# Another order of the PSUM fills and another place for a layer norm in a cross-attention + FFN kernel

### Which function is being tuned?

```python
# x, ctx: (32, 64, 512) f32; 16 heads, dk = 8, M = 4 channels per head
def attn(q, k, v):                      # q = layernorm(x), k = v = ctx
    qh, kh, vh = proj(q, Wq, bq), proj(k, Wk, bk), proj(v, Wv, bv)      # (b, h, s, dk, M)
    qh, kh, vh = (t + 0.1 * amp * einsum('bhsdi,hij->bhsdj', t, interference) for t in (qh, kh, vh))
    scores = einsum('bhqdm,bhkdm->bhqkm', qh, kh) / sqrt(dk)
    weights = softmax(scores, axis=3)
    out = einsum('bhqkm,bhkdm->bhqdm', weights, vh)
    return out.reshape(b, s, 512) @ Wo.T + bo
x = x + attn(layernorm(x), ctx, ctx)
h = layernorm(x)
scores = h @ gate_w.T + gate_b                          # 4 ranks: 8, 16, 32, 64
sel = argmax(softmax(scores))                           # top 1, its weight is 1
y = x + h @ W.T + b + (h @ A[:r].T @ B[:, :r].T for the rank r of sel)
```

### What was edited?

The fills of the six usual groups get another order in SLOTS (the slots of group 0 and of the last group stay). The norm of x for group g + 1, done in units 0 and 1 of group g, is done for group g + 2 in units 6 and 7 of group g instead; group 0 does both. The scaling step of the second norm moves from unit 4 to unit 3. In units whose slot B holds a c, x, h, f or W fill, VectorE empties slot B before the norms and masks, not after. The routing after xa becomes a step of its own: behind out_norm if xa is in slot A, behind the fills of slot B if it is there.

```diff
-    SLOTS = ((("o0",), ("v1",), ("c0", "c1"), ("x0", "x1"), ("q1",), ("h0", "h1"), ("k3", "xt"), ("f2",)),
-             (("v0",), ("o1",), ("k0", "k1"), ("q0",), ("k2",), ("xa",), ("f0", "f1"), ("f3",)))
+    SLOTS = ((("o0",), ("v1",), ("k0", "x0"), ("q0",), ("q1",), ("xa",), ("xt", "f0"), ("f2",)),
+             (("v0",), ("c0", "c1", "o1"), ("x1", "k1"), ("k2",), ("h0", "h1"), ("k3",), ("f1",), ("f3",)))
...
-                    dve.wait_ge(bank_drained[bank], it.drained(name))
-                    route(g - 1)
...
+            def routing(it):
+
+                dve.wait_ge(bank_drained[it.bank("xa")], it.drained("xa"))
+                route(it.g - 1)
...
-                if u == 0:
+                if it is ZERO and u == 0:
                     dve.wait_ge(x_loaded, (g + 2) * 16)
                     ln_stats(0, g + 1, x_sb)
-                elif u == 1:
+                elif it is ZERO and u == 1:
                     ln_rstd(0, g + 1)
-                    for name in it.slots[1][u]:
-                        do_fill(it, name)
                     dve.wait_ge(fill_done, it.done(it.names[0]))
                     ln_apply(0, g + 1, x_sb, xn)
...
                 elif u == 3 and it.post:
                     ln_rstd(1, g - 1)
-                elif u == 4 and it.post:
                     dve.wait_ge(fill_done, it.done("x1"))
                     ln_apply(1, g - 1, x1, hn)
+                elif u == 6 and g + 2 < NG:
+                    dve.wait_ge(x_loaded, (g + 3) * 16)
+                    ln_stats(0, g + 2, x_sb)
+                elif u == 7 and g + 2 < NG:
+                    ln_rstd(0, g + 2)
+                    dve.wait_ge(fill_done, it.done("h1" if it.post else "x1"))
+                    ln_apply(0, g + 2, x_sb, xn)
...
-                    norms(it, u)
-                    masks(it, u)
-                    if not (u == 1 and it.prep):
-                        for name in it.slots[1][u]:
-                            do_fill(it, name)
+                    if "xa" in it.slots[0][u]:
+                        routing(it)
+                    urgent = it is not FINAL and any(name[0] in "cxhfW" for name in it.slots[1][u])
+                    if not urgent:
+                        norms(it, u)
+                        masks(it, u)
+                    for name in it.slots[1][u]:
+                        do_fill(it, name)
+                    if "xa" in it.slots[1][u]:
+                        routing(it)
+                    if urgent:
+                        norms(it, u)
+                        masks(it, u)
```

More of the change, by code:

```diff
@@ L884, in _ @@
                 do_fill(AFTER, name)
+                if name == "xa":
+                    routing(AFTER)
             dve.wait_ge(y_begun, NG)
```

### Where does the old version spend its time?

One profiled execution on the slowest core, in us unless ns is written; L12 is line 12 of the kernel. 1 busy time (PEld: TensorE's weight loads), 2 busy tenths in 40 slices (PEclk: granted clock), 3 DMA queues, 4 the chain that ended last, 5 costly groups with the idle time before them and its releaser, 6 DMA issues.

```text
span 627.3 us, 15937 instructions
## 1 busy us (share of the span) xinstructions
PE 530.2 (85%) x7010; PEld 455.0 (73%) x7010; DVE 487.6 (78%) x1130; ACT 156.6 (25%) x292; POOL 146.4 (23%) x115
## 2 busy tenths in 40 slices
PE   4677889779899789979899689979898889778966
PEld 4666688558887688858887588768786788657846
DVE  4945977798768978797879977797969977788753
ACT  2521234113310341113311241113312231212110
POOL 0505111333030603042020703051111503050010
PEclk9967899899899899999899999989999899996996
DMA  6710010001000100010000200020000000000000
GB/s 218 245 67 1 2 57 14 2 34 36 2 35 2 68 2 2 36 35 35 3 34 2 69 3 1 36 68 3 2 34 1 3 2 1 36 2 1 2 34 33
DMA packets 12635, 19.76 MB, mean 32 GB/s; under 512 B 3540, under 2 KB 3540, under 8 KB 12568
## 3 DMA queue, kind: packets, MB, share of 16 engines
q1 hardware_dynamic: 9928, 13.52, 6.4%
q10 hardware_dynamic: 2640, 5.24, 2.5%
HBM read 14.57 MB, written 4.19 MB: 30 GB/s over the span
## 4 chain that ended last, share of the span: by engine, by line
PE 52%; DVE 39%; issue 3%; DMA 3%; ACT 2%; POOL 0%; SPq 0%; ACTq 0%; DVEq 0%; POOLq 0%
PE fill L946 26%; PE s_exp L1107 6%; DVE top L855 5%; DVE v_blk L706 4%; DVE rden L798 4%; PE o_ps L1048 4%; DVE xn L610 3%; PE fill L1016 3%; DVE qk_masked L692 3%; PE o_ps L1055 3%; DVE shift L868 2%; PE fill L957 2%; DVE st L578 2%; DMA hT_xbo<-in_L_xattn_Wo_dram 2%; PE s_exp L1104 2%
## 5 line engine op out<-in xcount | busy, mean ns | idle before, releaser
L556 ACT ACTIVATE prob<-s_exp 128x1024 f32<-128x1024 f32 x64 | 65.6, 1026 | 267.5 <-PE s_exp L1107 267.5
L417 POOL TENSOR_TENSOR k_top<-qk,chan_mask 128x1024 fp32r<-128x1024 f32 x32 | 62.1, 1942 | 228.3 <-ACT qk L500 174.8
L855 DVE TENSOR_REDUCE top<-s_max 128x16 f32<-128x1024 f32 x64 | 78.2, 1222 | 24.7 <-PE s_max L1070 24.1
L1107 PE MATMUL s_exp<-qk_masked 64*128 64x128 f32 x1024 | 76.9, 289 | 0.0
L455 POOL TENSOR_TENSOR x_y<-x_y,bf_row 128x512 f32<-128x512 f32 x16 | 22.2, 1410 | 210.2 <-DVE x_y L766 189.0
L1107 PEld LDWEIGHTS s_exp<-qk_masked 64*128 64x128 f32 x1024 | 67.2, 197 | 0.0
L798 DVE RECIPROCAL rden<-o_ps 128x128 f32<-128x128 f32 x64 | 61.3, 958 | 3.7 <-PE o_ps L1055 1.7
L500 ACT ACTIVATE qk<-fill,bqk 128x256 f32<-128x256 f32 x64 | 28.6, 472 | 126.2 <-PE fill L946 126.2
L864 DVE TENSOR_SCALAR shift<-turn 128x128 bf16<-128x128 f32 x64 | 18.4, 288 | 40.2 <-PE turn L1086 39.7
L692 DVE TENSOR_TENSOR qk_masked<-qk,chan_mask 128x1024 f32<-128x1024 f32 x32 | 40.2, 1257 | 12.0 <-ACT qk L500 12.0
L946 PE MATMUL fill<-cT_hi,wT_k_hi 128*128 128x256 f32 x128 | 42.5, 332 | 7.6 <-DVE cT_lo L657 7.6
(11 more groups left out here) (171 smaller groups left out, 1292.5 us busy)
## 6 DMA issues: line engine op xcount, KB each, us to landing
x_in<-in_x_dram SPq DMA_DIRECT2D x8, 512.0 KB, 3.9
c_in<-in_ctx_dram SPq DMA_DIRECT2D x8, 512.0 KB, 3.9
out_dram<-x_y SPq DMA_DIRECT2D x7, 512.0 KB, 2.8
qk<-in_L_xattn_Wk_dram ACTq DMA_DIRECT2D x1, 1024.0 KB, 5.5
qk_masked<-in_L_xattn_Wq_dram ACTq DMA_DIRECT2D x1, 1024.0 KB, 6.3
v_blk<-in_L_xattn_Wv_dram ACTq DMA_DIRECT2D x1, 1024.0 KB, 9.0
hT_xbo<-in_L_xattn_Wo_dram ACTq DMA_DIRECT2D x1, 1024.0 KB, 12.7
x_y<-in_L_ffn_W_dram ACTq DMA_DIRECT2D x1, 1024.0 KB, 15.4
```

The source lines that it names most:

```text
L417: nc.gpsimd.tensor_tensor(k_top[b % 2][:], k_sb[par][:, :, toks].unsqueeze(2).broadcast_to([P, KC, M, S]), chan_mask[:].unsqueeze(1).unsqu ...
L556: nc.scalar.activation(prob[:].rearrange("p a b c n -> p (a b c n)"), s_exp[:].rearrange("p a b c n -> p (a b c n)"), ACT.Exp, scale=SCALE)\
L855: nc.vector.tensor_reduce(top[:, :, 0:2 * M], s_max[:].rearrange("p r k m s -> p r (k m) s"), AX.X, ALU.max)\
L1107: last = mm(s_exp[:, r, kbl, mp, :], k_chan[b % 2][rows, kb, 2 * mp:2 * mp + 2].rearrange("p m s -> p (m s)"), q_par[b % 2][rows, kb].rear ...
```

### What were the times without the change?

| | |
|---|---|
| time, median of 3 | 628.52 us |
| the profiled execution's own time / its span | 629.44 us / 627.3 us |
| TensorE (PE) busy | 530.2 us, 85% |
| VectorE (DVE) busy | 487.6 us, 78% |
| ScalarE, GpSimd busy | 156.6 us, 146.4 us |
| mean granted TensorE clock | 0.94 |
| chain that ended last | PE 52%, DVE 39%, issue 3%, DMA 3% |
| top (L855), shift (L864 + 2 x L868), rden (L798): mean of one | 1222 ns, 288 + 2 x 285 ns, 958 ns |
| TensorE idle before turn (L1086), over the run | 18.6 us, for DVE top L855 |

### Did it help?

Run time went up by 4.8%.

The changed kernel takes 660.85 us (median, 660.43 to 661.74), the kernel before 628.95 us in the same comparison: ratio 1.048 (95% interval 1.043 to 1.054). It is 32 us slower; a gain was forecast.

The account below looks back on a forecast made before the run. TensorE, the longer engine, idles at handovers where VectorE is late: 60.4 own need + 6.5 idle + 1.0 clock = 67.9 us per group, 2.5 less, times six groups 15 us off 628.5; predicted 614 us, range 603 to 627.

Parts of the forecast that it names:

- walking the new order with the same durations: Whole group: VectorE durations from before, placed in the new order, leave TensorE 6.5 us idle, nearly as much as before.
- the fill behind the routing: xt, the TensorE fill that follows VectorE's routing: predicted to wait 1.3 us.
- the turns of units 7 and 0: Turns of units 7 and 0: predicted to leave TensorE idle about 1.1 us together.
- the turn of unit 4: Turn of unit 4: predicted to wait 0.7 us behind rstd and scaling.
- that of unit 5: Turn of unit 5: predicted to wait 1.2 us behind masks.
- idle in smaller pieces: Per group: waits nearly as long in sum but in smaller pieces, so only 1 of 3 us of clock loss stays.
- its need at full clock: Per group: TensorE's own work without idle or clock loss, taken as about 60.4 us.
- The bank wait: Unit 1: o1 needs c0's bank, emptied by VectorE only after v1, shift and out_norm; about 2.2 us idle.
- VectorE's unbroken work in units 0 to 2: Units 0 to 2: first and largest idle pocket, holding the norm of x; the change moves 5.4 us away.
- its second norm: Group 0: does a second norm and gives back perhaps 1 us.
- The last usual group: Last usual group: has no norm and gains about 1 us.
- The way to a slower time that was named: New waits in units 1 and 4 to 6 drop the clock, group 0 pays fully: period 70 to 71, about 632 us.

### Why was the prediction wrong?

**The main cause.** The new order makes VectorE's routing and maskings meet GpSimd's masking of k_top and q_top, and VectorE is held until GpSimd's instruction ends. With GpSimd's masking cut to a quarter, the changed kernel took 598.7 us in place of 660.9, while the kernel before took 626.8 in place of 630.4 in the same comparison: with the meetings short the change is a gain of 26 to 28 us, with them whole a loss of 32. VectorE's busy time shows the same: 487.6 us before and 514.7 after the change, but 473.9 and 474.7 with GpSimd's masking short. The routing is the worst of them. It stands directly ahead of a TensorE fill; GpSimd is set off by the last k fill, which the new order puts into unit 5, just ahead of the routing; and an 8-column instruction took 1.76 us in place of 0.17. With GpSimd merely made to wait until the routing was done, and nothing else changed, the kernel took 629.0 us.

The Trainium skill ("SBUF — State Buffer", section "Who interferes with whom") says: "A DVE instruction with two SBUF inputs contends with a GpSimd instruction that reads SBUF". By the same section the port pair that the two engines share is an exclusive lock, and the order of issue decides who blocks. The trace agrees, with the 1.76 us instruction that began 0.15 us after GpSimd's 1.89 us one and ended together with it.

**The step that failed: "walking the new order with the same durations".** The prediction took each VectorE duration from the profile of before and moved the work. Those durations do not hold beside a busy GpSimd. Two maskings that mostly took 1.22 and 0.69 us took 2.41 and 1.52 in unit 6 and 2.49 and 1.52 in unit 2, and the first two steps of the routing took 1.76 and 0.96 us in place of 0.17 and 0.16. The prediction said nothing of what GpSimd did at the new places. So the fill behind the routing was to wait 1.3 us and waited 3.3; the turns of units 7 and 0 were to wait 1.1 together and that of unit 7 alone waited 2.45; the turn of unit 3 was not to wait at all and waited 2.07. In all TensorE was to be idle for 6.5 us of a group and was for 11.0. With GpSimd's masking short it was idle for 5.2 us, the fill behind the routing waited 1.42, the turn of unit 7 0.61 and that of unit 3 not at all: with the meetings short the walk comes near, so it was the durations that it had wrong. (Two waits came out smaller than forecast in the changed kernel: the turn of unit 4 waited 0 in place of 0.7, that of unit 5 0.45 in place of 1.2.)

**The clock was mis-sized.** The prediction held that idle in smaller pieces would win back two of three microseconds per group. The three were read from one of the slower groups; over groups 1 to 5 of the kernel before, TensorE was busy 62.1 us on average, 1.7 above the 60.4 that the prediction took as its need at full clock. After the change it was busy 65.2 us on average, a clock loss of 4.7 where 1.0 was forecast. So a group that was to take 60.4 + 6.5 + 1.0 = 67.9 us took 60.4 + 11.0 + 4.7, or 76.2, on average. Waiting and clock are tied together: taking the routing's delay away saved 14 us of waiting and 32 us in all by the medians, and putting o1 ahead of c0 and c1 saved 24 us where its wait of 2.19 us per group is 13. So the savings don't add up one by one, and no exact share of the loss can be given to each.

**The bank wait: right in place and size, wrong in weight.** That o1 would wait 2.2 us for the bank of c0 was predicted, and 2.19 was measured. What it cost, 2.8 us per group against the old stretch, was not only idle: most of o1's products then ran at the lower level, 4.6 us for the fill against 3.0 in the kernel before. It is the second cause: with o1 first alone the kernel took 636.9 us.

**What was right.** VectorE's unbroken work in units 0 to 2 was a real pocket, and moving the norm of x out of it, with the new order of the fills, is worth having. Part of that pocket was a meeting too: the scaling of x, taken as 1.96 us, ran beside a GpSimd addition there and took 1.00 us at its new place, 5.8 us less over the run, which the prediction did not count. With the routing kept apart from GpSimd, the masking ahead of the emptying in unit 6, and o1 first, the whole computation took 596.8 us, and a group 63.75 us, less than the 67.9 of the forecast. Group 0 didn't pay for its second norm (62.0 against 63.2 us). The last usual group, which has no norm, took 6.5 us less than its neighbours in the changed kernel and yet gained nothing on the kernel before (68.5 against 68.4): units 1 and 5 took 2.8 and 1.6 us more, units 3 and 6 as much less. The way to a slower time that was named, new waits that each drop the clock (632 us), had half of the mechanism, the clock, and not the one that made the waits long.

What stays open: an order that clears the meeting in unit 2. With GpSimd's masking short this stretch took 7.7 us in place of 9.8, so about 2 us per group lie there; moving VectorE's masking ahead of the emptying lengthened it to 12.0 us, and no other order was tried.

### What carries over to other kernels?

Before moving a VectorE instruction with two inputs in SBUF, look up what GpSimd does at the new place: in this profile the loss looked like a longer busy instruction, not like a wait, so compare mean durations of equal shapes between two traces. GpSimd at 23% busy, with no other engine found waiting for it in the usual groups, was enough to turn a gain of 26 to 28 us into a loss of 32. Where short work that TensorE needs meets a long GpSimd instruction, make the engine with slack wait: that one edit gave back 32 us here. And price a wait on TensorE at more than its length where the clock falls behind it.

### What did the runs show of the hardware that was not expected?

- The hold depends on where the operands lie. Sorted by whether GpSimd was at work at the same time, the averages in the trace after are: top, from PSUM, 1.22 and 1.22 us; the reciprocal, from PSUM, 0.96 and 0.96; the statistics of x and x1, one SBUF input, 1.27 and 1.27 for a pair. Against that oT_lo, two SBUF inputs, goes from 0.28 to 0.81, the first masking from 1.22 to 2.26, an 8-column instruction from 0.17 to 1.75. In the trace before, the scaling of x, with a single tensor input in SBUF, also went from 1.00 to 1.96 us for a pair, so one input doesn't protect every instruction. (The last line of this section is GpSimd's work beside it.)
- The cost went not by the size of the held instruction but by what was left of GpSimd's: 2 columns took 0.96 us beside the q_top of 1.04 us.
- When both engines had long instructions of this kind, both lost: q_top took 2.02 us beside VectorE's masking and 1.04 without it.
- Whether TensorE fell to its lower level differed from group to group and from execution to execution of one kernel. With the routing kept apart, groups 2 to 5 took 70.0 to 71.6 us and the whole 623.9 to 637.2 us; where the idle pieces were short (596.8 us), these groups were 63.8 us each and the runs agreed within 1.3 us.

GpSimd, kernel before, group 3: the two additions beside the scaling of x, which ran from 274.95 to 276.91 us.

```profile
275.17 2.86 POOL L455 TENSOR_TENSOR x_y<-x_y,bf_row 128x512 f32<-128x512 f32 x2 [23.85 <-DVE x_y L766]
```
